# A four-layer graph network on one core: edges placed by source first, x expanded on TensorE and scattered as rows

### What is the reference?

```python
def _L0_gnn_ref(x, edge_index, W, b):
    src, dst = (edge_index[0], edge_index[1])
    neighbor_sum = segment_sum(x[src], dst, num_segments=x.shape[0])
    neighbor_count = segment_sum(ones(src.shape[0]), dst, num_segments=x.shape[0])
    neighbor_mean = neighbor_sum / clip(neighbor_count, 1.0)[:, None]
    return concatenate([x, neighbor_mean], axis=-1) @ W.T + b

x = _layernorm(x + _L0_gnn_ref(x, edge_index, L0_gnn_W, L0_gnn_b))
x = _layernorm(x + _L1_gnn_ref(...))   # attention over incoming edges
x = _layernorm(x + _L2_gnn_ref(...))   # 50 edge kinds, 4 bases, summed by src
x = _layernorm(x + _L3_gnn_ref(...))   # two-layer network on edges, summed by src
```

### Which lines change?

The record of an edge is scattered only once by the edge's own position, in source order, and now holds the position in destination order (`DST_POS`), the edge's kind and the pair of fields that the destination order needs (`MOVED`). Both positions come from one loop over groups: one-hot rows of both keys are summed into running totals in one PSUM bank by TensorE, and VectorE picks each edge's total. ScalarE counts the destination tiles with Sign, and copies fields. Layer 0 then walks the edges in source order: TensorE turns the one-hot matrix and multiplies it with the tile of x, which gives a row for each edge, and POOL scatters these rows of 131 words (x, a one, two fields) to destination order in DRAM, which ScalarE's queue has filled with padding rows before (1712 x 128 x 524 bytes = 114.8 MB). VectorE makes the kinds' coefficients and the out-degrees in the same walk. A new pass (`p0b`) streams the rows back and sums them by destination. `x_table`, the scatter by source between and during layer 1's passes, and the histogram are gone; semaphores of the node loops are shared.

The diff, cut to its core:

```diff
+    SRC_LOW, ATTR, KIND, DST_POS, MOVED = 1, 2, 4, 5, 6
+    NREC = SREC + 1
+    KEYS = 2
+    XROW = FEAT + 1 + DREC
+    DUMPS = RING * GROUP * P
...
-    recD_dram = dram("rec_by_dst", (P * CHUNKS, DREC))
+    rows_dram = dram("rows_by_dst", (P * CHUNKS + DUMPS, XROW))
...
-    x_table = dram("x_table", (NODES, FEAT))
...
+            def stage_nat(i, q):
+                if not (isinstance(i, int) and i == 0):
+
+                    sp.wait_ge(s_nscat[q], 64 * i)
+                if q == 0:
+                    sp.wait_ge(s_block, 5 * i + 5)
+                sp.dma_start(stN[:, q], natS[:, ds(16 * i + 4 * q, 4), :]).then_inc(s_nstage[q], 16)
+            pipeline(sp, [(stage_nat, 0)], groups=NAT_GROUPS)
...
-                            sp.wait_ge(p0.summed, when(i, q, 1))
+                            sp.wait_ge(s_rscat[q], 64 * i)
...
-            stage_records(p0, stD, recD_view)
+            stage_records(p0, stS, recS_view)
...
+            def load_x_rows(i, r):
+                if not (isinstance(i, int) and i == 0):
+                    sp.wait_ge(p0b.summed, wave(i, r, RING + 1 - WAVE))
+                sp.dma_start(rows8[:, r], rows_view[:, ds(32 * i + 4 * r, 4), :]).then_inc(s_wave[r], 16)
+            pipeline(sp, [(load_x_rows, 0)], ring=WAVE)
...
+            pool.memset(fill_flat, 0.0).then_inc(s_tmpl, 1)
...
+            def scatter_src(i, q):
+                pool.wait_ge(s_nstage[q], 16 * i + 16)
...
+                    pool.indirect_dma_start(out=recS_dram, out_offset=offset(stN[:, q, u, SREC:NREC].bitcast(I32)),
+                                            in_=stN[:, q, u, 0:SREC], in_offset=None).then_inc(s_nscat[q], 16)
+            pipeline(pool, [(scatter_src, 0)], groups=NAT_GROUPS)
+
+            def scatter_rows(i, q):
+
+                pool.wait_ge(s_payload, when(i, q, 1))
+                pool.wait_ge(s_rows, when(i, q, 3))
                 pool.sem_inc(s_go, 1)
                 for u in range(GROUP):
-                    pool.indirect_dma_start(out=recS_dram, out_offset=offset(posS_ring[:, q, u:u + 1]),
-                                            in_=natS_ring[:, q, u, :], in_offset=None).then_inc(s_nscat[1][q], 16)
+                    pool.indirect_dma_start(out=rows_dram, in_=G[:, q, u, 0:XROW], in_offset=None,
+                                            out_offset=offset(stS[:, q, u, DST_POS:DST_POS + 1].bitcast(I32))
+                                            ).then_inc(s_rscat[q], 16)
+            pool.wait_ge(s_rfill, 16 * ROW_FILLS)
+            pipeline(pool, [(scatter_rows, 0)])
...
-            gather_rows(p0, stD, x_table, FEAT)
...
             gather_rows(p1a, stD, xp_table, ROW)
-            with pool.Fori(EARLY // (RING * GROUP), NAT_GROUPS // RING) as i:
-                for q in range(RING):
-                    scatter_src(i, q)
-            for q in range(NAT_GROUPS % RING):
-                scatter_src(NAT_GROUPS // RING, q)
             gather_rows(p2, stS, y_table, FEAT)
...
+            act.wait_ge(s_setup, 2)
+            act.wait_ge(s_tiles, 1)
...
+            for t in range(BUCKETS + 1):
+                if t >= 2:
+                    act.wait_ge(s_sign, t - 1)
+                act.activation(sign_junk[:, t % 2], key_tiles[:, 1], ACT.Sign,
+                               scale=2.0, bias=half_step[:, t:t + 1], accum_out=signs[:, t:t + 1]
+                               ).then_inc(s_sign, 1)
+            act.activation(natS[:, :, 0].bitcast(I32), key_d, ACT.Copy).then_inc(s_fields, 1)
+            act.activation(natS[:, :, MOVED].bitcast(I32), key_s, ACT.Copy).then_inc(s_fields, 1)
+            act.wait_ge(s_kinds, 96)
+            act.activation(natS[:, :, KIND], kind, ACT.Copy).then_inc(s_fields, 1)
+            act.activation(natS[:, :, ATTR:ATTR + 2], attr_in, ACT.Copy).then_inc(s_fields, 1)
...
+            act.wait_ge(s_tmpl, 4)
+            for c0 in range(0, CHUNKS, FILL_CHUNKS):
+                c1 = min(CHUNKS, c0 + FILL_CHUNKS)
+                act.dma_start(rows_dram[0:P * CHUNKS, :].rearrange("(p c) k -> p (c k)", p=P)[:, c0 * XROW:c1 * XROW],
+                              fill_flat[:, 0:(c1 - c0) * XROW]).then_inc(s_rfill, 16)
...
-            act.wait_ge(s_hist_out, 1)
-            act.activation(hist, banks[7][:, 0:P], ACT.Copy).then_inc(s_hist_out, 1)
+            def turn_back(i, q):
+                act.wait_ge(p0.turned, when(i, q, 5))
+                act.wait_ge(p0.summed, when(i, q, 1))
+                act.wait_ge(s_degsum, when(i, q, 1))
+                act.activation(hotT[:, q % 2].rearrange("p u n -> p (u n)"), turned16[q % 2], ACT.Copy
+                               ).then_inc(p0.hotT, 1)
+
+            def take_rows(i, q):
+                act.wait_ge(p0.summed, when(i, q, 3))
+                if not (isinstance(i, int) and i == 0):
+                    act.wait_ge(s_rscat[q], 64 * i)
+                act.activation(G[:, q, :, 0:FEAT], banks[q % 2].rearrange("p (u f) -> p u f", u=GROUP), ACT.Copy
+                               ).then_inc(s_rows, 1)
+
+            def store_coefs(i, q):
+                act.wait_ge(s_coef, 12 * i + (3 * q + 3))
+                act.dma_start(recS_dram.rearrange("(p c) k -> p c k", p=P)[:, ds(16 * i + 4 * q, 4), SREC - BASES:SREC],
+                              coefs[:, q % 2]).then_inc(s_cstored[q % 2], 16)
+            pipeline(act, [(turn_back, 1), (take_rows, 0), (store_coefs, 0)])
...
+            pe.matmul(banks[3][:, 0:BUCKETS], ones, cnt, start=True, stop=True).then_inc(s_prefix_out, 1)
+            pe.wait_ge(s_sign, BUCKETS + 1)
+            pe.matmul(banks[4][:, 0:BUCKETS + 1], ones, signs, start=True, stop=True).then_inc(s_prefix_out, 1)
+            pe.wait_ge(s_prefix_in, 2)
...
+            def raise_totals(i, q):
+                pe.wait_ge(s_key_hot, when(i, q, 1))
+                one = key_hot[:, q]
+                for u in range(GROUP - 1):
+                    pe.matmul(running[:, :, u + 1:GROUP, :], ones16,
+                              one[:, :, u:u + 1, :].to_broadcast([P, KEYS, GROUP - 1 - u, BUCKETS]),
+                              start=False, stop=False, skip_group_check=True)
+                pe.matmul(running, upper16, one, start=False, stop=False, skip_group_check=True).then_inc(s_key_T, 1)
+                pe.wait_ge(s_key_pos, 8 * i + (2 * q + 1))
+                for u in range(1, GROUP):
+                    pe.matmul(running[:, :, 0:u, :], ones16, one[:, :, u:u + 1, :].to_broadcast([P, KEYS, u, BUCKETS]),
+                              start=False, stop=False, skip_group_check=True)
+                pe.matmul(running, lower16, one, start=False, stop=False, skip_group_check=True).then_inc(s_key_done, 1)
+            pipeline(pe, [(raise_totals, 0)], groups=NAT_GROUPS)
...
+            def turn_src(i, q):
+                pe.wait_ge(p0.hot, when(i, q, 1))
+                pe.wait_ge(p0.hotT, when(i, q, 1))
                 for u in range(GROUP):
...
+                    ins = pe.transpose(turned16[q % 2][:, u * P:(u + 1) * P], hot16[:, q, u, :], ident16)
+                ins.then_inc(p0.turned, 1)
+
+            def expand_x(i, q):
+                pe.wait_ge(p0.hotT, when(i, q, 3))
+                pe.wait_ge(s_rows, when(i, q, 1))
+                tiles = load_tiles(mapS, i, q)
+                for u in range(GROUP):
+                    ins = pe.matmul(banks[q % 2][:, u * P:(u + 1) * P], hotT[:, q % 2, u, :],
+                                    X[:, ds(tiles[u // PAIR], 1), :], start=True, stop=True)
+                ins.then_inc(p0.summed, 1)
+            pe.wait_ge(s_x, 32)
+            pipeline(pe, [(turn_src, 1), (expand_x, 0)])
+
+            def sum_rows(i, r):
+                q = r % RING
+                pe.wait_ge(p0b.hot, wave(i, r, 1))
+                pe.wait_ge(p0b.added, 16 * i + (2 * r + 6))
+                for u in range(GROUP):
+                    ins = pe.matmul(pair_out(q, u // PAIR, FEAT + 1), hot[:, q, u, :], rows8[:, r, u, 0:FEAT + 1],
+                                    start=(u % PAIR == 0), stop=(u % PAIR == PAIR - 1))
+                ins.then_inc(p0b.summed, 1)
+            pipeline(pe, [(sum_rows, 0)], ring=WAVE)
...
+            with dve.Fori(0, BUCKETS) as t:
+                dve.wait_ge(s_cnt, t + 1)
+                dve.tensor_scalar(wide.rearrange("p q u n -> p (q u n)")[:, 0:COLS], key_tiles[:, 0], iota[:, ds(t, 1)],
+                                  0.0, ALU.is_equal, ALU.add, accum_out=cnt[:, ds(t, 1)]).then_inc(s_cnt, 1)
...
+            dve.wait_ge(s_prefix_out, 1)
+            lay_out(0, banks[3][:, 0:BUCKETS])
+            dve.wait_ge(s_prefix_out, 2)
+            then(dve.tensor_scalar(signs, banks[4][:, 0:BUCKETS + 1], 0.5, None, ALU.mult))
+            then(dve.tensor_tensor(cnt, signs[:, 0:BUCKETS], signs[:, 1:BUCKETS + 1], ALU.subtract))
...
+            def key_one_hot(i, q):
+
+                dve.wait_ge(s_key_done, when(i, q, 1))
```

(127 more changed lines are left out.)

388 lines of the change are left out of this document (162 added, 226 removed).

### What did one profiled run look like?

The page is one execution under the profiler, slowest core; times in us unless marked ns, Lnnn a source line. Parts: engine busy times, 40 slices in busy tenths (PEclk is TensorE's granted clock), DMA queues, the critical chain, the costliest instruction groups (busy, mean ns, idle before and its releaser), DMA issues. The chain is left out here.

```text
span 15576.6 us, 219525 instructions
## 1 busy us (share of the span) xinstructions
PE 7926.8 (51%) x47825; PEld 6227.9 (40%) x47826; DVE 8359.3 (54%) x20655; ACT 2850.4 (18%) x8135; POOL 10689.2 (69%) x10885
## 2 busy tenths in 40 slices
PE   0000000255554268888777730277777677777665
PEld 0000000244444267777777720144444444444454
DVE  8888991244443257777677740244444422222598
ACT  0000000000000101111122210277777422222100
POOL 1777887777777777777777777677777377777300
PEclk9999999999999789999999975699999899999998
DMA  1000000122222234444533310022222333333553
GB/s 46 2 2 2 1 1 2 38 51 51 51 51 51 19 88 109 109 109 109 94 92 92 92 27 3 24 53 54 53 53 54 40 108 106 106 106 106 117 148 98
DMA packets 1084292, 980.52 MB, mean 63 GB/s; under 512 B 614161, under 2 KB 778653, under 8 KB 1083933
## 3 DMA queue, kind: packets, MB, share of 16 engines
q0 software_dynamic: 322304, 461.19, 13.9%
q1 hardware_dynamic: 638685, 290.94, 7.8%
q10 hardware_dynamic: 123264, 227.96, 3.9%
HBM read 718.54 MB, written 261.33 MB: 63 GB/s over the span
## 5 line engine op out<-in xcount | busy, mean ns | idle before, releaser
L593 POOL DMA_INDIRECT rec_by_dst<-staged_dst,staged_pos x1612 | 2063.6, 1280 | 817.4 <-issue 441.1
L611 POOL DMA_INDIRECT rec_by_src<-nat_src_ring,pos_src_ring x1612 | 1745.9, 1083 | 721.3 <-issue 393.8
L660 POOL DMA_INDIRECT gathered<-q_table,staged_rounds x1712 | 1669.6, 975 | 715.6 <-issue 631.9
L629 POOL DMA_INDIRECT gathered<-y_table,staged_src x1712 | 1712.0, 1000 | 552.1 <-issue 483.7
L629 POOL DMA_INDIRECT gathered<-x_table,staged_dst x1712 | 1698.7, 992 | 553.4 <-issue 535.1
L914 PE MATMUL bank<-wide,gathered 128*128 128x384 f32 x3424 | 1306.4, 505 | 1454.0 <-ACT wide L747 949.0
L629 POOL DMA_INDIRECT gathered<-xp_table,staged_dst x1712 | 1623.2, 948 | 543.0 <-issue 463.8
L879 PE MATMUL bank<-ident,gathered 128*128 128x128 f32 x13696 | 1665.9, 281 | 629.6 <-DMA gathered<-xp_table,staged_dst 624.5
L812 PE MATMUL bank<-gathered,hot 128*128 128x129 f32 (+1 forms) x6848 | 1342.1, 358 | 1167.0 <-DMA gathered<-x_table,staged_dst 1157.3
L879 PEld LDWEIGHTS bank<-ident,gathered 128*128 128x128 f32 x13696 | 1587.5, 193 | 697.9 <-issue 413.7
L747 ACT ACTIVATE wide<-hot,staged_src 128x128 f32<-128x128 f32 x5136 | 1591.9, 388 | 1418.7 <-DVE hot L1164 767.5
(11 more groups left out here) (251 smaller groups left out, 12408.2 us busy)
## 6 DMA issues: line engine op xcount, KB each, us to landing
xp_edges<-gathered ACTq DMA_DIRECT2D x428, 264.0 KB
gathered<-xp_edges SPq DMA_DIRECT2D x428, 264.0 KB
hidden<-wide ACTq DMA_DIRECT2D x428, 256.0 KB, 2.1
wide<-hidden SPq DMA_DIRECT2D x216, 256.0 KB, 2.8
gathered<-hidden SPq DMA_DIRECT2D x212, 256.0 KB, 3.1
gathered<-x_table,staged_dst POOLq DMA_INDIRECT x1712
gathered<-xp_table,staged_dst POOLq DMA_INDIRECT x1712
gathered<-y_table,staged_src POOLq DMA_INDIRECT x1712
```

Of the source, the lines that this page charges most:

```text
L593: pool.indirect_dma_start(out=recD_dram, out_offset=offset(stP[:, q, u:u + 1]), in_=stD[:, q, u, :], in_offset=None).then_inc(s_nscat[0][q ...
L611: pool.indirect_dma_start(out=recS_dram, out_offset=offset(posS_ring[:, q, u:u + 1]), in_=natS_ring[:, q, u, :], in_offset=None).then_inc( ...
L629: pool.indirect_dma_start(out=G[:, q, u, 0:width], out_offset=None, in_=table, in_offset=offset(st[:, q, u, 0:1].bitcast(I32))).then_inc(s ...
L660: pool.indirect_dma_start(out=G[:, q, u, 0:FEAT], out_offset=None, in_=q_table, in_offset=offset(stM[:, h, q, u, 0:1].bitcast(I32))).then_ ...
```

### What were the times without the change?

| what | value |
|---|---|
| median of the launches | 15,578.03 us (15,577.46 to 15,578.35) |
| the profiled execution: time, span of its core | 15,578.35 us, 15,576.6 us |
| busy share: POOL, VectorE, TensorE, ScalarE | 69%, 54%, 51%, 18% |
| opening scatter by destination | about 330 to 2850 us |
| layer 0's gathers of x | about 2850 to 5135 us |
| p1a's gathers | about 5510 to 7710 us |
| p1b, then node loops and norms | about 7720 to 9035, to 9260 us |
| p2's gathers begin | about 9930 us |
| last edge pass p3b | about 14,626 to 15,435 us |

### Did it help?

The kernel now needs 3.0% less time.

The changed kernel takes 15,108.43 us (median of 4 launches, 15,094.30 to 15,123.19) where the kernel before takes 15,577.74 us: 469 us less, ratio 0.9699 with a 95% interval of 0.9683 to 0.9716.

A forecast was written before the change was run, and what follows sets the result against it. Until the last pass, GpSimd's (POOL's) issue of one indirect DMA per 128 edges sets the end. Stage ends summed to the y gather at 9655 us against 9930: 275 us less, some 30 kept back, giving 15,330 us, range 15,050 to 15,700.

The forecast's parts named there:

- two tails: Stretches with POOL alone, about 5320 to 5510 and 9260 to 9930 us, put at 190 and 670 us; removed.
- The opening scatter: First scatter, now by source: from 250 us, 700 issues at 1.36 and 912 at 1.28 us, end 2500 us.
- The fill: Writes 115 MB beside the opening scatter: some 400 us of all engines, of which 130 us are charged.
- The streaming pass: Added pass after the row scatters, shaped like the last edge pass (809 us) without the floors: 680 us, end 5700.
- the stages of layer 1: The xp gather (2200), second attention pass (1315) and loops behind it (225) lead to 9655 us, where the y gather starts.
- the 30 us kept back for waits: Of the 275 us less at the y gather, some 30 us were kept back for new waits.
- two stretches: Source of the record scatter's price: 22 in 30 us beside the ranking, 1.36 us; 234 in 300 beside idle VectorE, 1.28.
- The row scatter in place of the gather: Layer 0: 1712 gathers of x swapped for 1712 row scatters at 1.47 us each, 2520 us, end 5020.
- The node loops behind the pass: Loops after the streaming pass: 215 us, to 5915 us.
- The way to slower: Fill delays small scatters its whole 400 us, row scatter takes 1.7 us: some 660 us more, 15,980 us; slower 0.20.

### Why the forecast had the direction and half the size

The forecast was 248 us less (15,330), the launch took 469 us less (15,108). The steps, one by one:

**The main cause.** The kernel before scattered all edges twice on GpSimd, whose indirect DMAs run in program order, and the gathers of the next layers stood behind the second scatter. With that scatter alone left out of the kernel before, the first gather of layer 2 moved from 9948 to 8993 us, 955 us earlier, of which two tails with nearly nothing but GpSimd at work are 223 and 720 us. That is the largest term of the gain. The forecast named this cause and put the tails at 860 us. The run is one execution, on a chip where the kernel before took 22 us less, so some 20 us of the 955 may be the chip's.

**The opening scatter, the step that missed.** The forecast had this stage end at 2500 us; the next stage began at 2368. It began at 167 us and not at 250, an estimate without a row behind it: 83 us. The traces show what came ahead of it: in the kernel before, VectorE ranked a whole block over the 50 tiles, some 143 us of work, before the first scatter could go at 328 us; in the changed kernel about ten rounds of the new loop over groups, 18 us, came first. No run leaves this out by itself. The stage's length was put at 2250 us and was 2201, or 2109 with the fill spread over the stage, against 2120 forecast without a fill. The fill was charged with 130 us; at once it cost 92 us more than spread. So the start is the term that was mis-sized most.

**The rest of the miss.** The streaming pass with the node loops took 855 us for 895, the stages of layer 1 some 27 us less than forecast, and the 30 us kept back for waits were not needed. The row scatters took 11 us more than forecast. Of the limits read from slices of 50 us, the end of the opening stage in the kernel before was at 2899 us and not at 2850, which does not enter the sum, and the first gather of layer 2 was at 9948 us and not at 9930, which does. With the opening stage and 26 us given back after layer 2 began, these make some 210 us (132 + 40 + 27 + 30 - 11 + 18 - 26), the distance from 15,330 to the profiled 15,121.

**What the forecast counted and did not explain.** It took the scatter's price from two stretches, beside the ranking and beside an idle VectorE, and passed over the one between them, in which 220 issues took 600 us, 2.73 us each. There VectorE ran 200 instructions of 3.1 us that multiply by the kinds' coefficients. With that loop alone left out of the kernel before, the scatter ended 383 us earlier and the launch took 383 us less. The change moved this work out of the opening stage, and this is why the scatter got shorter although a fill was laid over it: from its first issue to the next stage it took 2571 us before, 2189 without the loop, 2201 in the changed kernel. The forecast came near to that length by the choice of its two stretches, not by a reading of the cause; that is luck.

**The row scatter in place of the gather.** Forecast 1.47 us for each, measured 2531.2 / 1712 = 1.48. The surcharge was an allowance for "VectorE's added work"; its cause is in the main one instruction, the 800-element product of 1.59 us in each group of four issues. The 1712 issues took 353 us more than 0.957 us each, and 313 us of that lie on the 430 that began while the product ran. Without the coefficients' arithmetic an issue took 982 ns and not 1163. Two fifths of what that frees are lost again: the stage got 182 us shorter and not 310, since GpSimd then waits 192 us for rows, where it had waited 20.

**The streaming pass.** Forecast 680 us. From the last row scatter to the first gather of layer 1 it is 855 us, and 168 without a pass between (the kernel before without its second scatter), so 687 us. The last edge pass was a sound model, but the 680 does not follow from it: 809 us less the 293 us of the floors would be 516, and the forecast took off 129 by judgment. The node loops behind the pass were priced at 215 us and took the 168.

**The way to slower.** It needed the fill to cost its whole 400 us and a row scatter 1.7 us; its two terms, 270 and 394 us, give 15,990 us with the forecast, not 15,980. The fill took about 300 us (114.8 MB at 383 GB/s) and cost 92 us more than when spread over the stage; the row scatter came to 1.48 us.

In one sum: 955 us gained by the scatter's absence; 533 by an earlier and shorter opening stage; 313 lost to dearer issues in layer 0, measured against that same kernel without the second scatter, and 687 lost to the new pass; 6 us in the rest up to layer 2. In the profiled executions that makes 481 us at the first gather of layer 2 (955.3 + 533.1 - 313.3 - 687.5 - 6.4); 26 us of it are given back behind it, in stages that the change leaves alone. With the fill spread, or without the coefficients, the same stretch was 10 and 6 us longer than before. Why stays open: the runs come from more than one chip, the kernel before took 15,556 to 15,590 us beside them, and terms of 30 us or less show no cause.

### What carries over to other kernels?

Ask first of an engine that issues in program order what stands behind its background work: the second scatter ran for some 2640 us beside and between other stages, and leaving it out showed that 943 of them stood in the open and held up whole layers. When the price of an issue is read from windows, look at every stretch of the stage: one with a price twice as high is a cause to be named, here long two-operand VectorE instructions beside GpSimd. Before cutting such an instruction for its own sake, see what stands next in the ring; here two fifths of the issues' gain turned into a wait for rows, and most of it when the product was cut in four.

### What did the runs show of the hardware?

**An issue of an indirect DMA is held until a two-operand VectorE instruction ends.** An issue takes 0.96 us, with 0.30 us to the next, for 8-byte records as for 524-byte rows. In a stretch beside instructions of 3.1 us with two SBUF tensors it took 2.43 us on the mean (2.73 us with the idle time), and 2.20 us where it began 0.23 us into one of 1.59 us. Of the issues that began while such an instruction ran, 200 beside those of 3.1 us and 430 beside those of 1.59 us, nine in ten ended 0.83 to 0.85 us after it. An issue that began 0.46 us ahead of such a product took 0.98 us, and one beside a reduction, with one input, 0.96 us. Cut in four products of 0.51 us each, the same arithmetic left the mean issue at 1007 ns in place of 1163, though VectorE spent more time on it. The product itself took 1578 to 1651 ns in all 428 cases, 300 of which began while an issue was under way, so its own duration shows no wait. The Trainium skill, in "SBUF — State Buffer", sections "SBUF: two separate sides" and "Who interferes with whom", says that a VectorE instruction with two SBUF inputs contends with a GpSimd instruction that reads SBUF, and that whichever starts first holds the shared pair for the whole instruction. The trace agrees where VectorE was first, with the numbers above; where GpSimd was first, VectorE's durations show no wait.

**A large fill held up small transfers on another queue.** While 114.8 MB of padding rows went out at 383 GB/s, the staging of records kept GpSimd waiting 23 times, 116 us in all, against 14 times and 4 us with the fill spread over the stage; one scatter in two was made (98 for 183 in 250 us). The Trainium skill, in "DMA: Bandwidth & Descriptors", section "Queues, rings and completion order", says that each DMA engine takes turns between its queues by whole packets; the waits here fit that, and no run separates it from other reasons.

**TensorE ran a whole stage at the lower clock.** In the row stage it was 45% busy (1085 of 2400 us) with a granted clock of 0.50, its 1.2 GHz level, after 1050 us of idleness at 0.50; the profile's records of the matmuls with x lasted 440 ns on the mean there. In the streaming pass behind it, at 72% busy, the clock was 1.00, the 2.4 GHz level. In the kernel before layer 0's pass was 50% busy at 1.00, and the records of its 128x129 products lasted 439 ns, so the 440 ns by itself doesn't show what the clock cost. GpSimd waited 20 us for rows in the row stage, so the clock can have cost the changed kernel little; whether it lengthens the waits for rows that came up when issues got cheaper, no run here shows.
